# Products of states and queries taken for four steps in one VectorE instruction

**Profiler page.** One profiled execution on the slowest core, in us unless ns is written; L12 is line 12 of the kernel. 1 busy time (PEld: TensorE's weight loads), 2 busy tenths in 40 slices (PEclk: granted clock), 3 DMA queues, 4 the chain that ended last, 5 costly groups with the idle time before them and its releaser, 6 DMA issues.

```text
span 1895.1 us, 37230 instructions
## 1 busy us (share of the span) xinstructions
PE 1408.7 (74%) x7062; PEld 1209.2 (64%) x7062; DVE 1701.2 (90%) x10935; ACT 1623.4 (86%) x7142; POOL 57.7 (3%) x72
## 2 busy tenths in 40 slices
PE   6576758598685868868597785869868587885596
PEld 5465747487574757657476674757657475765495
DVE  4799998989899998998989899998999989898974
ACT  3699998989899898998989899898989989897973
POOL 0000000000000000000000000000000000000000
PEclk9577779799796978979798897989979797896798
DMA  5807152260804408061350805316080440806100
GB/s 110 186 3 159 29 124 65 46 145 4 183 5 100 91 18 173 4 149 38 71 120 6 185 2 121 69 41 150 4 174 14 93 97 12 179 3 147 42 1 4
DMA packets 78809, 150.14 MB, mean 79 GB/s; under 512 B 53040, under 2 KB 62192, under 8 KB 62192
## 3 DMA queue, kind: packets, MB, share of 16 engines
q1 hardware_dynamic: 78576, 147.77, 35.9%
HBM read 142.41 MB, written 5.31 MB: 78 GB/s over the span
## 4 chain that ended last, share of the span: by engine, by line
DVE 51%; PE 27%; issue 11%; DMA 5%; ACT 3%; POOL 2%; SPq 2%; DVEq 0%; POOLq 0%; ACTq 0%
PE cell_ps L365 10%; DVE DEL L715 10%; DVE UU L725 9%; DVE PR L710 9%; DVE WT L719 8%; DVE PQ L733 7%; DVE HG L656 5%; PE acc L339 3%; PE up L326 3%; PE up L327 3%; DMA KB<-key_rows 2%; POOL KSS L292 1%; DMA QB<-query_rows 1%; DMA key_rows<-KT 1%; PE kq_ps L326 1%
## 5 line engine op out<-in xcount | busy, mean ns | idle before, releaser
L524 ACT ACTIVATE QS<-SR,BT 128x32 f32<-128x32 f32 x4032 | 1067.3, 312 | 39.4
L530 ACT ACTIVATE SR<-UU 128x64 f32<-128x64 f32 x2048 | 511.8, 250 | 63.3 <-DVE UU L725 34.0
L710 DVE TENSOR_TENSOR PR<-SR,KB 128x66 f32<-128x66 f32 x2048 | 453.7, 222 | 107.3 <-ACT SR L530 97.3
L339 PE MATMUL acc<-WD,HG 128*128 128x128 f32 x2048 | 398.4, 298 | 137.8 <-DVE HG L656 132.8
L365 PE MATMUL cell_ps<-PQ,IDENT 128*128 128x128 f32 (+1 forms) x2048 | 491.5, 392 | 0.0
L339 PEld LDWEIGHTS acc<-WD,HG 128*128 128x128 f32 x2048 | 332.3, 199 | 224.2 <-DVE HG L656 210.5
L719 DVE TENSOR_TENSOR WT<-KB,DEL 128x64 f32<-128x64 f32 x2048 | 444.5, 217 | 14.3
L725 DVE TENSOR_TENSOR UU<-QS,WT 128x64 f32<-128x64 f32 x2048 | 443.9, 217 | 2.2 <-issue 2.1
L715 DVE TENSOR_REDUCE DEL<-PR 128x2 f32<-128x66 f32 x2048 | 435.8, 213 | 1.0
L365 PEld LDWEIGHTS cell_ps<-PQ,IDENT 128*128 128x128 f32 x2048 | 400.1, 203 | 33.8 <-issue 5.3
L733 DVE TENSOR_TENSOR PQ<-SR,QB 128x128 f32<-128x128 f32 x1024 | 286.5, 280 | 4.6 <-DMA QB<-query_rows 4.0
(11 more groups left out here) (108 smaller groups left out, 1177.3 us busy)
## 6 DMA issues: line engine op xcount, KB each, us to landing
KB<-key_rows SPq DMA_DIRECT2D x256, 264.0 KB, 13.7
QB<-query_rows SPq DMA_DIRECT2D x256, 256.0 KB, 17.0
key_rows<-KT SPq DMA_DIRECT2D x64, 33.0 KB, 2.3
WU<-in_w_up SPq DMA_DIRECT2D x4, 512.0 KB, 6.8
WD<-in_w_down SPq DMA_DIRECT2D x4, 512.0 KB, 7.5
query_rows<-QT SPq DMA_DIRECT2D x64, 32.0 KB, 2.0
XA<-in_x SPq DMA_DIRECT2D x32, 32.0 KB, 2.1
out_y<-OT SPq DMA_DIRECT2D x32, 32.0 KB, 1.9
```

Source lines behind the costliest of these rows:

```text
L339: ins = pe.matmul(acc[u][:, 0:D], HG[:, e % DEEP, u, :], WD[:, e, :], start=(e == 0), stop=False)
L524: ins = act.activation(QS[:, g, :], SR[:, (t - 1) % RING, g, 0:N], ACT.Identity, scale=beta[:, hh, h, t:t + 1])
L530: act.activation(SR[:, t % RING, g_of(h), 0:N], UU[:, g_of(h), :], ACT.Tanh).then_inc(s_done, 1)
L710: dve.tensor_tensor(PR[:, g_of(h), :], SR[:, (t - 1) % RING, g_of(h), :], KB[:, t, g_of(h), :], ALU.mult).then_inc(prod_done, 1)
```

**Timings so far.**

| | before |
|---|---|
| median of 3 runs (lowest to highest) | 1897.73 us (1897.63 to 1900.67) |
| the profiled execution's own time | 1896.84 us |
| span of the profile | 1895.1 us |
| VectorE busy | 1701.2 us (90% of the span), 10935 instructions |
| ScalarE busy | 1623.4 us (86%), 7142 instructions |
| TensorE matmuls busy | 1408.7 us (74%), 7062 instructions |
| VectorE's idle time before PR, ended by ScalarE's SR | 97.3 us, 84 times |
| the chain that ended last | DVE 51%, PE 27%, issue 11%, DMA 5%, ACT 3% |

**Task.**

```python
def step(S, inp):
    k, v, q, beta = inp
    kn = k / (jnp.linalg.norm(k, axis=-1, keepdims=True) + 1e-06)
    retrieved = jnp.einsum('bhij,bhj->bhi', S, kn)
    delta = v - retrieved
    S = jnp.tanh(beta[..., None] * S + delta[..., None] * kn[..., None, :])
    Sq = jnp.einsum('bhij,bhj->bhi', S, q)
    out = Sq * jax.nn.silu(Sq)
    return (S, out)
S_final, outs = jax.lax.scan(step, S0, (k_all, v_all, q_all, beta_all))
```

**Patch.**

`times_q` returns at once in three of four steps. In the fourth it multiplies the states of the last four steps by their queries in one instruction of 512 columns, at the place in VectorE's order where the product of that fourth step stood. The waits on the queries' transfer and on the sums of the tile before are taken by the first step of the four, and the counter of finished products rises by four at a time.

```diff
+BATCH = 4
...
             def times_q(j, t):
-                if t % GRP == 0:
-                    dve.wait_ge(qb_in[t // GRP], 64 * (j + 1))
-                if t % HALF == 0 and (not isinstance(j, int) or j >= 1):
-                    dve.wait_ge(sq_done, 2 * (j - 1) + t // HALF + 1)
+                if t % BATCH < BATCH - 1:
+                    return
+                first = t + 1 - BATCH
+                if first % GRP == 0:
+                    dve.wait_ge(qb_in[first // GRP], 64 * (j + 1))
+                if first % HALF == 0 and j >= 1:
+                    dve.wait_ge(sq_done, 2 * (j - 1) + first // HALF + 1)
                 dve.wait_ge(s_done, n_of(j, t, 1) + 2)
-                dve.tensor_tensor(PQ[:, t, :, :], SR[:, t % RING, :, 0:N], QB[:, t, :, :], ALU.mult).then_inc(pq_done, 1)
+                steps, slots = slice(first, t + 1), slice(first % RING, t % RING + 1)
+                dve.tensor_tensor(PQ[:, steps, :, :], SR[:, slots, :, 0:N], QB[:, steps, :, :],
+                                  ALU.mult).then_inc(pq_done, BATCH)
```

**Forecast.** VectorE and ScalarE, passing the state back and forth, were taken to bound the recurrence. A loss of 0.16 us x 256 = 41 us, about 13 us of it vanishing, gave 1897.7 + 28 = 1926 us; predicted 1925, range 1888 to 1950 us.

**Effect.** Run time stayed within half a per cent, up by 0.43%.

The kernel with the change takes 1906.98 us (median of 6 runs, 1906.12 to 1907.93) against 1898.45 us before (6 runs, 1896.46 to 1900.67): a ratio of 1.0043, 95% interval 1.003 to 1.0056. It is slower, as forecast, but by 8.5 us where 27 were forecast, and inside the stated range (1888 to 1950 us). TensorE's granted clock, 0.855 in the trace before and 0.863 after, did not fall, so it is not what made the kernel slower.

The account below looks back on a forecast made before the run.

Parts of the forecast that it names:

- The cost of the wide product: Between the second half's reduce and outer product: 512 columns take 658 ns, about 0.38 us over one narrow product, delaying both halves.
- What the removed products give back: In the three steps of four without a product: some 0.08 us each in loaded steps, averaged 0.22 us for all three.
- the net loss: Per group of four steps: 0.38 us added less 0.22 us given back, 0.16 us lost, 41 us over 256 groups.
- The floor that ScalarE sets: In steps that also carry feed-forward work: ScalarE's 1.42 us with its silus added, estimated at 1.54 us per step.
- the step before: Length of a step carrying feed-forward work in the kernel without the change: 1.62 us from one product to the next.
- quiet steps: Steps without feed-forward work: ScalarE needs about 1.42 us with no room left, so a removed product saves almost nothing.
- How many groups count: Over the whole recurrence, 64 steps for each of 16 tiles: the loss of 0.16 us applies to 256 groups, 41 us.
- waits at tile boundaries: Where one tile follows another: about 13 us of the 41 us lost was expected to vanish there.
- The way to the other side: VectorE's issue limits throughout, each removal gives 0.20 us: near 1842 us, some 1880 if in half the steps; chance faster 0.17.

**Why the direction was right and the size was not.**

**The main cause of the outcome.** One product of 512 columns in place of one of 128 holds up the recurrence by 0.363 us once in four steps, and the three removed products give back only 0.104 us each, in the 31 of 64 steps of a tile where VectorE and ScalarE set the pace. Per tile that is 8 x 0.363 - 23 x 0.104 = 0.51 us, over 16 tiles an estimated 8.2 us against the 8.5 us measured. Elsewhere the change moved the average tile by 0.11 us at most in any part, up or down. The two terms were each shown alone: with the wide product added to the narrow ones (1965.78 us) the steps that hold it grew by the same 0.363 us and the others did not change (0.006 us); with a narrow product in one step of four, and no wide one (1863.59 us), the other steps shrank by 0.107 us.

**The cost of the wide product: right.** It was forecast at 0.38 us in the chain of both halves. VectorE's order grew by 0.40 us, and 0.363 us of it came through to the step. ScalarE's idle time before the tanh rose from 34.0 to 103.4 us.

**What the removed products give back: the step that failed.** The forecast was 0.22 us for the three steps together; measured are 3 x 0.104 = 0.31 us. The cost and the gain nearly cancel, so this cuts the net loss from 0.16 to 0.05 us per group of four steps. By so little was the direction right. The floor that ScalarE sets was estimated well, at 1.54 us: steps without a product take 1.56 us on average in steps 15 to 45. Wrong was the step before, read as 1.62 us from one pair of products; its mean over the same steps was 1.67 us. And quiet steps, counted in the average as giving nothing, are few: steps 44 and 45 of 64. That ScalarE is what limits there was then tried: with its two scalings made one in both kernels the removed products gave back 0.165 us each, close to the 0.17 us by which VectorE's order gets shorter.

**How many groups count: wrong in its reason.** The prediction held that nothing but VectorE and ScalarE sets the recurrence's pace; it took all 256 groups and let 13 us vanish in waits at tile boundaries, a figure that no run shows. What the runs show is that TensorE sets the pace in a tile's first 15 steps: it is busy in all of the 30.9 us, and the stretch lasted 30.91 us before, 30.87 us with the change, 30.93 us with four wide products on top and 30.99 us with most products gone. A quarter of the groups stands there and on average costs or gains nothing; at the forecast's own 0.16 us these 64 groups are 10 us, so the 13 us came near in size by luck. VectorE's 90% and TensorE's 74% of the whole span hide that the two take turns as the limit.

**The way to the other side.** The prediction's case for a faster kernel was VectorE's issue as the limit throughout, with 0.20 us for each removal. 0.20 us is what VectorE's order gains in a gap that holds another instruction; in an empty gap it is 0.08 us, since VectorE has to wait for the reduce there. Making ScalarE's two scalings one opened a part of that way: the changed kernel then came to 1891.0 us against 1893.7 us for the kernel before with the same lightening, a difference that is not settled, since the intervals overlap. TensorE's last matmul of the feed-forward pass became the next limit in step 46.

**Grouping and a saturated engine.** The Trainium skill (Perfetto Trace Analysis, section Optimizing Scalar/DVE Operations) says that grouping work into larger operations can improve throughput if the engine is saturated, and that breaking instructions up may let work finish sooner where an engine that isn't saturated causes bubbles on others. The trace bears out the first only for VectorE's own time: that for the products fell from 286.5 to 174.8 us, yet the kernel became slower, although VectorE was busy in 47.75 of 48.13 us where the loss arose. The second agrees in so far as ScalarE's idle time before the tanh rose from 34.0 to 103.4 us with the wider instruction, but here VectorE was near full.

**What to carry to other kernels.**

In a recurrence that two engines pass back and forth, price a wider instruction by what it adds at one place in the chain, and the removed ones by what the partner engine's pace lets through; the saving in the engine's own time is only an upper bound. Take the price of a removal from the gap it leaves: an instruction that stands in the wait for a reduce costs less there than its issue time. And cut the span into stretches and ask in each which engine sets the pace before multiplying a gain by the number of repeats.

**What the runs showed of the hardware that was not expected.**

The record of a product grew by 403 ns for 384 more columns (683 - 280 ns), 1.05 ns per column, and the same 0.40 us appeared in VectorE's order from reduce to outer product in both kinds of gap, also with the narrow products left in place. And an instruction of 128 columns that takes 280 ns by its record cost VectorE's order 0.20 us behind another instruction and 0.08 us in the wait for a reduce: neither is its recorded duration.
